# Early split of the shared gated rows, a second buffer for the tiles' tokens, and another order in the first slot

## What was changed

Four things change. In even slots the copy of the shared gated rows and their split stand right after the next block's up-weights, ahead of `silu(s)` and `hidden(s)`. The tokens' chunks have two buffers and a semaphore each, and a chunk's load is issued eleven slots or so earlier than its use. ACT's wait for all stored bits stands ahead of unit 7's weights and no longer ahead of unit 1's. In slot 0 `silu` and `hidden` come first, two of the last four scans go behind the rest of slot 0 on DVE, and unit 1's first half is copied ahead of the last signs.

```diff
-            xtile = sb("xtile", [P, 2, 2 * P], phase=middle)
+            xtile = [sb("xtile0", [P, 2, 2 * P], phase=middle)]
...
-            sb("space1", [P, 992], phase=middle)
+            sb("space1", [P, 480], phase=middle)
+            xtile.append(sb("xtile1", [P, 2, 2 * P], phase=middle))
...
# SP, ahead of the slots and in step(s)
             store_bits(1, 1)
-            sp.wait_ge(st_low, 1)
             load_chunk(1)
...
-                    if s == CHUNK_SLOT[c - 1] + (1 if c % 2 else 6):
-                        sp.wait_ge(st_low, c)
+                    if s == CHUNK_SLOT[c - 2] + 5:
+                        sp.wait_ge(st_low, c - 1)
                         load_chunk(c)
...
# ACT, shared_high(u, half)
                     if u == 1:
                         act.wait_ge(v_out, 16 * NCH)
+                    if u == NS - 1:
                         for b in range(NBITS):
                             act.wait_ge(bits_out[b], bits_stored(b))
...
# ACT, step(s)
+                if s == 0:
+                    silu(s)
                 if s + 1 < FULL:
                     expert_high(s + 1, UP, eup_exp, gu_ps)
-                if s < FULL:
+                if phase == 0 and k:
+                    shared_hidden_high(k - 1)
+                if 0 < s < FULL:
                     silu(s)
                 if s + 1 < FULL:
                     tokens_high(s + 1)
-                if phase == 0 and k:
-                    shared_hidden_high(k - 1)
...
                 if s == 0:
+                    shared_high(1, 0)
                     signs(NG - 1)
-                    shared_high(1, 0)
...
# DVE, ahead of the slots and in step(s)
-            scans(11)
+            scans(11, [0, 1])
...
+                if s == 0:
+                    hidden(s)
                 if s + 1 < FULL:
                     expert_low(s + 1, UP, eup_exp, eup_low)
-                if s < FULL:
+                if phase == 0 and k:
+                    shared_hidden_low(k - 1)
+                if 0 < s < FULL:
                     hidden(s)
...
                     routing_share(s + 1)
-                if phase == 0 and k:
-                    shared_hidden_low(k - 1)
...
                 if s == 0:
+                    scans(11, [2, 3])
                     shared_low(1, 0)
```

More of the change, by code:

```diff
@@ L285, in build @@
         proj_ps, v_read = sem("proj_ps"), sem("v_read")
-        sw_in, xtile_in = [sem(f"sw_in{b}") for b in range(2)], sem("xtile_in")
+        sw_in, xtile_in = ([sem(f"{n}{b}") for b in range(2)] for n in ("sw_in", "xtile_in"))
         ew_in = [sem(f"ew_in{r}") for r in range(3)]
@@ L400, in load_chunk @@
                 for b in range(2):
-                    sp.dma_start(xtile[:, b, :].rearrange("p (t n) -> p t n", n=P),
-                                 xT_dram[2 * q:2 * q + 2, :, 2 * a + b, :].rearrange("t p n -> p t n")).then_inc(xtile_in, 16)
+                    sp.dma_start(xtile[a][:, b, :].rearrange("p (t n) -> p t n", n=P),
+                                 xT_dram[2 * q:2 * q + 2, :, 2 * a + b, :].rearrange("t p n -> p t n")).then_inc(xtile_in[a], 16)
             def load_residual(v):
@@ L807, in chunk_high @@
                 q, a = c // 2, c % 2
-                act.wait_ge(xtile_in, 32 * (c + 1))
+                act.wait_ge(xtile_in[a], 32 * (q + 1))
                 at_least(act, sx_ps, 2 * NS * q - 1 + a)
-                act.activation(xst_r[:, 0, 2 * a:2 * a + 2], xtile[:, :, :], ACT.Copy).then_inc(st_high, 1)
+                act.activation(xst_r[:, 0, 2 * a:2 * a + 2], xtile[a][:, :, :], ACT.Copy).then_inc(st_high, 1)
             def tokens_high(s):
@@ L1524, in chunk_low @@
                 dve.wait_ge(st_high, c + 1)
-                dve.tensor_tensor(xst_r[:, 1, 2 * a:2 * a + 2], xtile[:, :, :], as_f32(xst_r[:, 0, 2 * a:2 * a + 2]),
+                dve.tensor_tensor(xst_r[:, 1, 2 * a:2 * a + 2], xtile[a][:, :, :], as_f32(xst_r[:, 0, 2 * a:2 * a + 2]),
                                   ALU.subtract).then_inc(st_low, 1)
```

## The computation

```python
xn = layernorm(x)
# attention: project, binarize along time, agree causally, retrieve
xx = shift(xn) - xn
xq, xk, xv = (xn + xx * x_q) @ Wq.T, (xn + xx * x_k) @ Wk.T, (xn + xx * x_v) @ Wv.T
qb, kb = 2 * schmitt_bits(xq) - 1, 2 * schmitt_bits(xk) - 1      # 8 heads of 64, a scan over the tokens
xo = softmax(where(causal, qb @ kb.T, -inf)) @ sigmoid(xv)
attn = emb1 * xo + emb0 * (1 - xo)
# mixture of experts: 64 experts (D 512, F 128), 4 of them for each token
combine = top4(softmax(logits))                                  # logits from Wr and a task mix
out = einsum(silu(xn @ Wg[e]) * (xn @ Wu[e]) * combine, Wd[e])   # routed part
for i in range(2):                                               # shared part, hidden width 512
    out += (silu(xn @ Sg[i]) * (xn @ Su[i])) @ Sd[i]
return x + attn + out
```

## The kernel as it stood

| | before |
|---|---|
| median of 3 runs (lowest to highest) | 1187.93 us (1184.29 to 1188.14) |
| time of the profiled execution | 1194.66 us |
| its span, mean granted clock | 1192.9 us, 0.982 |
| busy: PE, DVE, ACT, POOL | 1098.2 (92%), 896.6 (75%), 870.8 (73%), 322.7 (27%) us |
| chain that ended last | PE 63%, DVE 9%, ACT 7%, DMA 7%, POOL 6%, issue 5% |
| 189 to 215 us (first slots) | PE busy 18.39 us, granted clock 0.74, DMA share 0.67 |
| 600 to 700 us (middle of the slots) | PE busy 92.61 us, granted clock 1.00, DMA share 0.81, 266 GB/s |
| 900 to 1190 us (attention) | PE busy 271.23 us, granted clock 0.98, DMA share 0.55 |
| expert weights, one slot's load | 127 loads, 768.0 KB each, 6.1 us from issue to landing |

### Profiler output for the unedited kernel

How to read it: one execution, slowest core, us unless ns; L and a number is a source line. 1 busy time by engine, 2 the same in 40 slices (tenths; PEclk the granted TensorE clock), 3 DMA queues, 4 the chain that set the end, 5 groups by cost and what they waited for, 6 DMA issues and landing times.

```text
span 1192.9 us, 20825 instructions
## 1 busy us (share of the span) xinstructions
PE 1098.2 (92%) x6912; PEld 885.1 (74%) x6942; DVE 896.6 (75%) x1627; ACT 870.8 (73%) x1465; POOL 322.7 (27%) x346
## 2 busy tenths in 40 slices
PE   7999997998999998998998998998989999969998
PEld 5887886887888887888887887887875555535555
DVE  7779996787767766777777766776757787857877
ACT  4777997676666665666666665665659999969997
POOL 3000041222222322222322222222302888820000
PEclk9999998999999999999999999999999999989999
DMA  9721165897887886877887976886856989841301
GB/s 352 249 72 55 36 210 194 282 345 255 274 278 254 293 274 230 280 269 251 295 275 238 306 245 228 301 262 229 292 171 207 159 147 161 139 69 45 122 12 36
DMA packets 103499, 250.31 MB, mean 210 GB/s; under 512 B 11808, under 2 KB 40608, under 8 KB 103008
## 3 DMA queue, kind: packets, MB, share of 16 engines
q1 hardware_dynamic: 84016, 194.72, 46.7%
q0 software_dynamic: 19376, 54.24, 20.7%
HBM read 189.88 MB, written 59.05 MB: 209 GB/s over the span
## 4 chain that ended last, share of the span: by engine, by line
PE 63%; DVE 9%; ACT 7%; DMA 7%; POOL 6%; issue 5%; SPq 0%; DVEq 0%; ACTq 0%; POOLq 0%
PE psum L962 54%; POOL acc L597 6%; DMA acc<-y_dram,sloti 5%; PE psum L1102 4%; DVE xT_r L1530 4%; ACT xT_r L815 3%; DVE hT_r L1556 2%; PE psum L1194 2%; PE psum L1115 1%; ACT ph L936 1%; DVE chosen L1536 1%; ACT pf L934 1%; ACT ew_r L794 1%; PE psum L1005 1%; DMA vraw<-v_dram 1%
## 5 line engine op out<-in xcount | busy, mean ns | idle before, releaser
L1513 DVE TENSOR_TENSOR ew_r<-eraw,ew_r 128x1024 fp32r<-128x1024 f32 (+1 forms) x254 | 243.6, 959 | 74.3 <-ACT ew_r L794 62.2
L962 PE MATMUL psum<-ph,v_r 128*65 128x512 f32 (+3 forms) x640 | 218.2, 389 | 9.4 <-DVE pl L1649 9.1
L962 PE MATMUL psum<-xst_r,sw_r 128*128 128x256 f32 x1536 | 217.4, 291 | 0.0
L962 PE MATMUL psum<-ew_r,xT_r 128*128 128x256 f32 x1524 | 215.0, 291 | 0.2
L1649 DVE TENSOR_TENSOR pl<-pf,ph 128x1024 fp32r<-128x1024 f32 (+1 forms) x160 | 176.2, 1118 | 50.7 <-ACT ph L936 47.7
L794 ACT ACTIVATE ew_r<-eraw 128x1024 fp32r<-128x1024 f32 (+1 forms) x254 | 214.2, 843 | 0.0
L562 POOL COPY idx_now<-table 128x1 uint32<-128x1 uint32 x127 | 63.3, 499 | 540.1 <-DVE chosen L1536 408.1
L962 PEld LDWEIGHTS psum<-ew_r,xT_r 128*128 128x128 f32 x1524 | 191.6, 191 | 12.2 <-DVE xT_r L1530 0.8
L962 PEld LDWEIGHTS psum<-xst_r,sw_r 128*128 128x128 f32 x1536 | 194.5, 193 | 0.2
L934 ACT ACTIVATE pf<-psum 128x1024 f32<-128x1024 f32 (+1 forms) x160 | 154.4, 980 | 20.8 <-PE psum L1194 18.7
L815 ACT ACTIVATE xT_r<-psum 128x512 fp32r<-128x512 f32 x127 | 76.0, 598 | 116.6 <-PE psum L1102 116.6
(11 more groups left out here) (172 smaller groups left out, 1573.2 us busy)
## 6 DMA issues: line engine op xcount, KB each, us to landing
eraw<-wexperts SPq DMA_DIRECT2D x127, 768.0 KB, 6.1
y_dram<-ysb SPq DMA_DIRECT2D x127, 256.0 KB, 3.8
sraw<-wshared SPq DMA_DIRECT2D x8, 768.0 KB, 6.7
v_dram<-vals SPq DMA_DIRECT2D x4, 1040.0 KB, 4.7
vraw<-v_dram SPq DMA_DIRECT2D x8, 520.0 KB, 7.7
reg_b<-x SPq DMA_DIRECT2D x4, 1024.0 KB, 9.8
xn_dram<-reg_b SPq DMA_DIRECT2D x4, 1024.0 KB, 6.9
xT_dram<-xnT SPq DMA_DIRECT2D x16, 256.0 KB, 3.9
```

The costliest lines, as they stand in the source:

```text
L962: mm = pe.matmul(dst, lhs[a], rhs[b], start=first and n == 0, stop=last and n == 2)
L1513: dve.tensor_tensor(ew_r[s % 2][:, 1, cols], eraw[:, s % 3, cols], as_f32(ew_r[s % 2][:, 0, cols]), ALU.subtract).then_inc(done, 1)
```

## Timing with the edit

Faster: a run takes 5.6% less time than it did.

| | before | after |
|---|---|---|
| median (lowest to highest), 4 runs each | 1186.30 us (1184.29 to 1188.14) | 1121.11 us (1115.73 to 1122.00) |
| ratio to before, 95% interval | | 0.9441 [0.9406, 0.9477] |
| span of the profiled execution, granted clock | 1192.9 us, 0.982 | 1119.5 us, 0.991 |
| busy PE, DVE, ACT | 1098.2 (92%), 896.6 (75%), 870.8 (73%) us | 1079.4 (96%), 892.9 (80%), 865.4 (77%) us |
| expert weights, issue to landing | 6.1 us | 6.7 us |

What follows compares the result with a forecast made beforehand. TensorE was taken as the bound in the slots, busy 92.61 of 100 us. Gains of 50, 17 and 3 us sum to 70 us, giving 1118 us; some 6 us off the gain makes 1124 us, between 1110 and 1146.

Steps and rivals of the forecast that it cites:

- 50 us for the even slots: TensorE's wait for the low part of the shared gated rows goes: 63 pairs of slots at 0.8 us, 50 us.
- 17 us for the late chunk: TensorE's 17.4 us of "issue" waits follow from ScalarE's waits for the odd token chunk; loading it ten slots ahead saves 17 us.
- The two terms: 50 us for the even slots and 17 us for the odd chunk, entered with 3 us more in a sum of 70 us.
- 3 us for slots 0 and 1: ScalarE waited 4.79 us for stored bits in slot 1; scans and signs must still be made, so only 3 us.
- 6 us held back, for late weights and for a wait on VectorE in the first slots: Some 6 us off the gain: DMA share from 0.81 to about 0.88 may delay expert weights; first slots keep a VectorE wait.
- The rival, less clock for a TensorE without gaps: Clock 0.88 in place of 1.00 over some 620 us of slots costs 85 us, about 1203 us; chance of slower 0.03.

Runs made afterwards that it cites:

- experiment 44: No run number, 44 is us: changed kernel with copy and split of shared gated rows put back, 1165.10 us, ratio 0.9813 to before; split worth 44 us.

## Review

### Why the prediction was right

The main cause is shown: with the copy and the split of the shared gated rows moved ahead of silu and the routed gating, TensorE no longer waits 0.5 us in each even slot. Putting them back into the changed kernel gave 1165.1 us in place of 1121.1 us, beside the kernel before at 1189.9 us and 1186.3 us: 44 us of the 65 us by the ratios. The rest is the second buffer for the chunks, the halves in which the tokens of a pair of tiles are loaded: that and the early split, without the new order in slot 0, gave 1121.2 us, the same as everything within some 6 us. The two are not independent, and how the gain is shared out depends on which is taken away: without the early split the kernel takes 44 us more, without the second buffer (and with slot 0 as before) 1156.6 us, 35 us more.

- **50 us for the even slots** (63 pairs of slots at 0.8 us each). The trace shows 47.8 us and the experiment 44 us. The reason given held: the gated rows were ready in the slot before and the split only stood behind other work. Which of the two queues mattered the prediction did not say. With ScalarE's copy alone moved, TensorE waited 29.3 us for the split as before; it was VectorE's. Of the 2.6 us that are missing, 1.5 us are in the 56 even slots from slot 16 on, which fell by 0.77 us each and not by 0.8. The other 1.1 us are in the first seven pairs: there the even slots went from 6.15 to 5.4 us (slot 2 from 8.4 to 6.9 us), but the odd ones behind them from 4.8 to 5.0 us. In these VectorE has a unit's shared weights to split as well (0.96 us each time), and in the trace TensorE starts the routed down-matmuls right behind VectorE's low part of the hidden rows.
- **17 us for the late chunk**, taken from TensorE's idle time. The path was right, a late load that TensorE feels through ScalarE's queue, and the term too small: the seven slots lost 22.9 us in the trace. Idle was 16.7 us of that (the remaining 0.7 us of the 17.4 us is a wait at the last slot, which stayed); the rest is mostly the clock behind the three longest stops (2.87 to 3.58 us of idle), which made slots of 9.4 to 10.2 us, while stops of 1.4 to 2.5 us of idle made slots of 6.4 to 7.5 us. Timed, the buffers alone gave 18 us, interval 13 to 23, which does not tell the two sizes apart.
- **The two terms were simply added**, which was right for the whole change and would have been wrong for half of it: the split alone took the kernel from 1187.9 to 1156.6 us, 31 us and not 48, because with shorter even slots the same load came later for its slot. TensorE's idle in the seven stops rose from 16.7 to 22.5 us, and six of them were followed by a lowered clock. The second buffer removes the stops, and the split is then worth its 44 us.
- **3 us for slots 0 and 1**. The traces bear it out and the times cannot: from the first up-matmuls of slot 0 to the transpose of slot 2, this part makes 26.0 us into 22.9 us alone, 24.9 into 21.8 us beside the two buffers, and 25.2 into 21.4 us beside buffers and split. In the times it is lost in the spread of the runs: alone it gave ratio 0.999, interval 0.996 to 1.002, that is between 5 us faster and 2 us slower. ScalarE's wait for the stored bits, 4.79 us, had no worth of its own, since the scans and signs that led to the store had to be made anyway: ScalarE waits 3.4 us for the scans instead. This much the prediction had said.
- **6 us held back, for late weights and for a wait on VectorE in the first slots**. This step failed for the weights. The DMA share went from 0.81 to 0.87, as forecast, and a load of weights took 6.7 us to land in place of 6.1 us, but TensorE did not feel it: it was busy 510 of 510 us from 290 us to 800 us, and ScalarE waited 0.5 us in all for expert weights. The first slots do keep a wait on VectorE, and it adds 1.6 us to their odd slots. That the forecast of 1124 us lies so near to 1121 us is in part luck: the sum had one term too large by 2 us and one too small by 6 us, and came to 70 us, which is what the slots of the two traces differ by (70.4 us); and the 6 us taken off for a reason that did not come about nearly made up for the median gain being 65 us. The traced execution of the kernel before was 8 us slower than the median, which may be why its waits overstate the gain; that is argued, not shown.
- **The rival, less clock for a TensorE without gaps**: the granted clock stayed at 1.00 over 510 us without a gap, and no run shows the 0.88 that the rival reckoned with in a stretch of the slots where TensorE had no gap. What lowered the clock in them were stops, the opposite of that reading. The Trainium skill (TensorE: Matmul & The Clock Gate, "What's actually happening") describes the gate in this sense, activity releases the throttle, and the traces here agree: 0.66 in the 5 us behind a stop of 3.14 us, 1.00 where TensorE ran without one.

### What to carry to other kernels

When a tensor is finished in one iteration and used late in the next, look where its last conversion stands in the in-order queue of the engine that makes it: here 0.8 us in each of 63 even slots hung mostly on the position of one VectorE instruction, with VectorE itself idle a quarter of the time. A DMA wait in such a queue stops what stands behind it, as ScalarE's wait of 3.99 us did here with a copy that had nothing to do with the load, and the profile may call that "issue" on another engine; follow it to the queue's own wait. Shortening iterations makes a load that takes as long as before come later for its use, so look for such a load before judging a speed-up by itself, and price TensorE's stops with the slow clock that can follow them.

### What the runs showed that was not expected

- The seven stops of TensorE for a late chunk differ from each other and from run to run (slots of 6.2 to 11.8 us in the kernels with one chunk buffer, 4.8 us without a stop). Those followed by a lowered clock cost about 1.5 us more than the others beyond their idle time, one of them 2.5 us. The idle time alone does not tell which they are: a stop of 2.77 us had a lowered clock behind it in one kernel, a stop of 3.10 us had none in another. The kernel before ranges over 12.7 us in 19 runs (1181.74 to 1194.40 us).
- Each part alone gave 31 us (early split), 20 us (second buffer) and nothing that the times resolve (order in slot 0), and all together 65 us.
- Moving only ScalarE's copy gave 8 us (ratio 0.993, interval 0.9905 to 0.9954) without touching the wait that it was aimed at; the chunk slots were shorter by 9 us in its one trace, by less idle time and by three lowered clocks that did not come, and the reason stays open.
